# Another opening order in a differential-attention and soft-MoE layer on eight cores: the first projection's loads alone, head group 1 projected in heads 0 and 1

## Chip, cores and metric

One Trainium2 (trn2) chip, all 8 cores. Each core takes one of the 8 batch rows and runs the same program; nothing is exchanged between cores. The metric is the device time of the slowest core in microseconds (us).

## What is computed

```python
# X: (8, 512, 256); D = 256, H = 16 heads, dh = 16, value width 32
Q, K, V = proj(Wq), proj(Wk), proj(Wv)               # each (b, H, n, 32)
Q1, Q2 = jnp.split(Q, 2, axis=-1); K1, K2 = jnp.split(K, 2, axis=-1)
lam = jnp.exp(jnp.sum(lq1 * lk1, axis=-1)) - jnp.exp(jnp.sum(lq2 * lk2, axis=-1)) + 0.8
attn = softmax(causal(Q1 K1 / 4)) - lam * softmax(causal(Q2 K2 / 4))
O = attn @ V;  O = O / rms(O) * rms_scale * 0.2
x = layernorm(X + concat(O) @ Wo.T)
# then a soft mixture of 8 experts x 128 slots
xn, sn = rmsnorm(x), rmsnorm(slot_embeds)
logits = xn . sn;  dispatch = softmax over tokens;  combine = softmax over slots
h = gelu(slots @ w1 + b1);  eo = h @ w2 + b2
x = layernorm(x + combine @ eo)
```

## The kernel before

Each engine has its own stream, written out in program order; semaphores tie the streams together. In the attention part all engines follow one list, `ORDER` (made by `attention_order`): each engine walks the list and acts on the steps that are its own. A step is (kind, a, b).

**Projection.** The 16 heads are 4 head groups (hg) of 4 heads. For one group, b = 0 makes Q and b = 1 makes K: `Q0`, `Q1`, `Q2`, `QK` are four matmuls of 256 columns in TensorE's stream (L500; each runs as two passes in the trace), `QH` is ScalarE's copy of the result's high part into `stage[n % 2]` (L739, n = 2 * hg + b), `QL` is VectorE's subtraction that gives the low part (L935, L938). SyncE (SP) then writes both parts to DRAM (`qk_scr`, L452, 256 KB each) and, after the group's b = 1, reads them back in another layout into `q_stack[hg % 2]` and `k_stack[hg % 2]` (`load_stack`, L442, eight DMAs and 1.5 MB a group). q_stack's loads wait until the write of stage 0 has landed, k_stack's until that of stage 1 has. ScalarE's `QH` of n waits until the write of n - 2 has landed (`stage_out`).

**Scores.** Head h has six units (`S_UNITS`). `S` is TensorE's matmul (L527), three units ahead of the others; `E` is VectorE's mask and row maximum (L973) and ScalarE's exp (L756). `CR`, `CW`, `CD` of head h come in head h + 1 (VectorE L984, L989, L995, GpSimd L856, L860), the transposes `T` and their copies `TE` (L764, L980) in heads h + 2 and following, `PW`/`PV` once a group. The first `S` of a group waits for all its stack loads (`stack_in`).

**The order around the change.** Before: group 0's steps, `SS` (sums of squares of the slots, VectorE), group 1's steps, `V`/`VE` (values), `NS` and `SN`/`SE` (slots normed and transposed), then the scores; group 2's projections lie in heads 1 and 2, group 3's in heads 3 and 4 (`QH` and `QL` two and more units after `QK`, so in the head that follows). `LD` and `LA` (lambda) lie in head 0.

**Queues.** SP's queue carries the first part of w_qk (256 KB), the rest of it (768 KB), the mask (256 KB), the stage writes and the stack loads. Behind group 1's stack loads (L457) it issues the late loads, 4.3 MB: w_o, rms_col, head_mean, x, gamma, b1, b2 (1 MB), and w1 and w2 of expert 0 (1 MB each). ScalarE's queue carries x_t (512 KB), w_v (512 KB), slot (1 MB), slot_gamma (128 KB), ident (64 KB) and, behind `staged >= 2`, lam_in (512 KB). A DMA-issuing instruction stands in its engine's stream, so what is behind it on that engine waits for it.

Of the kernel before, what the change touches and what calls it, by code (L numbers as in the profile page):

```python
# [29 lines left out]
P = 128  # L30
NT, DC, HG, HC = N // P, D // P, HD // P, HID // P
# [31 lines left out]

SN_PIECES = 4
P_SLOTS, AT_SLOTS = 3, 8
W_SLOTS, W_EARLY, W_STACKS = 5, 1, 3

# [5 lines left out]
def attention_order():  # L74

    first, second = ([(kind, hg, b) for b in range(2) for kind in ("Q0", "Q1", "Q2", "QK", "QH", "QL")] for hg in range(2))
    order = first + [("SS", 0, 0)] + second + [(kind, j, 0) for j in range(NT) for kind in ("V", "VE")]
    order += [("NS", 0, 0)] + [(kind, n // 2, n % 2) for n in range(SN_PIECES) for kind in ("SN", "SE")]
    slots = {}

    def at(h, u, *step):
        slots.setdefault((h + u // NU, u % NU), []).append(step)

    for h in range(H):
        for u, (make, take) in enumerate(((12, 14), (13, 16), (16, 17))):
            at(h + make // NU, make % NU, "T", h, u)
            at(h + take // NU, take % NU, "TE", h, u)
        at(h + 1, 1, "CR", h, 0)
        at(h + 1, 2, "CW", h, 0)
        at(h + 1, 5, "CD", h, 0)  # L100
    at(0, 2, "LD", 0, 0)
    at(0, 4, "LA", 0, 0)
    for n in range(SN_PIECES):
        at(H // 2 + 2 * n, 3, "NH", n, 0)
        at(H // 2 + 2 * n + 1, 3, "NL", n, 0)
    for hg in range(2, HG):
        for b in range(2):
            for kind, u in (("Q0", 1), ("Q1", 2), ("Q2", 3), ("QK", 4), ("QH", 6), ("QL", 7)):
                at(2 * hg - 3 + b, u, kind, hg, b)
    for hg in range(HG - 2):  # L110

        for k, j in enumerate(PV_ORDER):
            if k == 0:
                at(GH * hg + 6 + k, 0, "PW", hg, j)
            at(GH * hg + 6 + k, 3 if k == 0 else 0, "PV", hg, j)
        h = GH * hg + 6 + NT - 1
        for step, u in (("OC", 3), ("OS", 4), ("MS", 8), ("MR", 11), ("RW", 14), ("RT", 16), ("RX", 17)):
            at(h + u // NU, u % NU, step, hg, 0)

    for k, j in enumerate(PV_ORDER):  # L120
        if k == 0:
            at(H - 2, 0, "PW", HG - 2, j)
        at(H - 2 + k // 2, 1 + k % 2 * 2, "PV", HG - 2, j)

    scores = [("S", h, u) for h in range(H) for u in range(NU)]
    order += scores[:S_AHEAD]
    for n, (_, h, u) in enumerate(scores):
        order += scores[n + S_AHEAD:n + S_AHEAD + 1] + [("E", h, u)] + slots.pop((h, u), [])

    a, b, p, q = H - 2, H - 1, HG - 2, HG - 1  # L130
    assert set(step for steps in slots.values() for step in steps) == {
        (kind, h, u) for h in (a, b) for u in range(NTU) for kind in ("T", "TE")} | {
        (kind, b, 0) for kind in ("CR", "CW", "CD")}
    return order + [
        ("WR", 0, 0), ("WR", 1, 0), ("CR", b, 0), ("T", a, 0), ("CW", b, 0), ("T", a, 1), ("OC", p, 0), ("TE", a, 0),
        ("CD", b, 0), ("TE", a, 1), ("T", a, 2), ("TE", a, 2), ("OS", p, 0), ("WR", 2, 0), ("T", b, 0), ("MS", p, 0),
        ("MR", p, 0), ("T", b, 1), ("TE", b, 0), ("TE", b, 1), ("T", b, 2), ("PW", q, 0), ("PV", q, 0), ("TE", b, 2),
        ("SQ", 0, 0), ("PV", q, 1), ("PV", q, 3), ("PV", q, 2), ("WR", 3, 0), ("WO", 0, 0), ("OC", q, 0), ("OS", q, 0),
        ("RW", p, 0), ("MS", q, 0), ("RT", p, 0), ("MR", q, 0), ("WO", 0, 1), ("RX", p, 0), ("RW", q, 0), ("RT", q, 0),
        ("WO", 1, 0), ("WO", 1, 1), ("RX", q, 0), ("WO", p, 0), ("WO", p, 1), ("WO", q, 0), ("WO", q, 1)]  # L140
# [20 lines left out]
def layer(nc, t, out):  # L161
    ctx = ExitStack()
    with ctx:
        def sem(name):
            return ctx.enter_context(nc.semaphore(name))
# [14 lines left out]
        ident = keep("ident", [P, P])  # L180
# [42 lines left out]
        x_t = keep("x_t", [P, DC, N])  # L223
        w_qk = keep("w_qk", [P, HG, 2, DC, P])
        w_v = keep("w_v", [P, DC, HD])
# [4 lines left out]
        k_stack = [keep(f"k_stack{k}", [P, GH, N], F32R) for k in range(2)]  # L230
# [9 lines left out]
        a = base  # L240
# [14 lines left out]
        at = stack_at  # L255
# [9 lines left out]
        at = after_at  # L265
# [64 lines left out]
        def s_seq(h, u):  # L330
            return NU * h + u

        (first_in, qk_in, v_in, mask_in, slot_in, lam_in_s, ident_in, late_in, b_in) = (sem(x) for x in (
            "first_in qk_in v_in mask_in slot_in lam_in_s ident_in late_in b_in").split())
        w_in = [sem(f"w_in{e}") for e in range(E)]
        (misc_ready, qk_hi, staged, scores_ready, masked, exp_done, combined, trans_ready, o_ready, o_copied,
         o_squared, ms_ready, inv_ready, wide_ready, dve_chain, pool_chain, slot_squares, slot_norms,
# [82 lines left out]
        with nc.Block() as block:  # L420

            @block.sync
            def _(sp):
                sp.dma_start(w_qk[:, 0], t["w_qk"][:, 0]).then_inc(first_in, 16)
                sp.dma_start(w_qk[:, 1:], t["w_qk"][:, 1:]).then_inc(qk_in, 16)
                sp.dma_start(mask[:], t["mask"]).then_inc(mask_in, 16)

                def load_stack(hg, b):
# [16 lines left out]
                for kind, a, b in ORDER:  # L445
# [8 lines left out]
                    if b == 1:  # L454
                        for k in range(2):
                            load_stack(a, k)
                    if (a, b) == (1, 1):  # L457

                        for dst, name, s in ((w_o, "w_o", late_in), (rms_col, "rms_col", late_in),
                                             (head_mean, "head_mean", late_in), (x_res, "x", late_in),  # L460
                                             (gamma, "gamma", late_in), (b1_sb, "b1", b_in), (b2_sb, "b2", b_in)):
                            sp.dma_start(dst[:], t[name]).then_inc(s, 16)
                        for e in range(W_EARLY):
                            sp.dma_start(w1_sb[e][:], t["w1"][e]).then_inc(w_in[e], 16)
                            sp.dma_start(w2_sb[e][:], t["w2"][e]).then_inc(w_in[e], 16)
# [17 lines left out]
            def _(pe):  # L483
                mm = nc.tensor.matmul

                for kind, a, b in ORDER:
# [5 lines left out]
                    if kind in Q_STEPS:  # L492

                        if (kind, a, b) == ("Q0", 0, 0):
                            pe.wait_ge(first_in, 32)
                        if (kind, a, b) == ("Q0", 1, 0):
                            pe.wait_ge(qk_in, 16)
                        step = Q_STEPS.index(kind)
# [223 lines left out]
            @block.scalar  # L722
            def _(act):
                ac = nc.scalar.activation
                for dst, name, s in ((x_t, "x_t", first_in), (w_v, "w_v", v_in), (slot_raw, "slot", slot_in),
                                     (slot_gamma, "slot_gamma", slot_in), (ident, "ident", ident_in)):
                    act.dma_start(dst[:], t[name]).then_inc(s, 16)
                for kind, a, b in ORDER:
                    if kind == "QH":
                        n, m = 2 * a + b, misc("QK", a, b)  # L730
                        if n == 2:

                            act.wait_ge(staged, 2)
                            act.dma_start(lam_in[:], t["lam_in"]).then_inc(lam_in_s, 16)
                        if n >= 2:
                            act.wait_ge(stage_out[n % 2], 32 * (n // 2))
                        act.wait_ge(misc_ready, m + 1)
# [454 lines left out]
```

## Time and profile before

| | us |
|---|---|
| median of 3 runs | 273.4 |
| lowest, highest | 272.77, 274.9 |
| span of the profiled execution, slowest core (core 0) | 271.9 |
| spans of the eight cores | 267.3 to 271.9 |

The profile is one execution, traced on all cores; the rows below are core 0's. The span runs from the first to the last instruction; the median of the runs is 1.5 us above it. Busy times are VectorE 208.3 us (77%), TensorE's matmuls 215.1 (79%), ScalarE 162.5 (60%) and GpSimd 92.7 (34%). PE is TensorE, DVE VectorE, ACT ScalarE, POOL GpSimd; SPq and ACTq are DMA issues by SyncE and ScalarE. In brackets behind an instruction stands how long its engine had been idle and what ended that.

### The profile page before, as it was taken

What the parts mean: (1) busy time and instruction counts of PE and PEld (TensorE: products, weight loads), DVE (VectorE), ACT (ScalarE), POOL (GpSimd) and SP (SyncE); (2) the same over time, 40 slices, a digit from 0 to 9 for tenths busy, and PEclk for the clock granted to TensorE, in tenths of its full rate; (3) what the DMA queues carried; (4) which work ended last, traced back from release to release, by engine and by line L of the source; (5) the groups of instructions that cost most, each with busy time, mean ns of one, the idle gap of its engine ahead of it and who ended that gap; (6) DMA issues with size and microseconds to landing.
All of it is one profiled execution on the core that took longest, in us unless ns stands there. A gap on an engine that the chain in (4) does not pass through costs nothing.

```text
span 271.9 us, 4068 instructions; the slowest of 8 cores (267.3 to 271.9 us)
## 1 busy us (share of the span) xinstructions
PE 215.1 (79%) x1320; PEld 168.5 (62%) x1320; DVE 208.3 (77%) x543; ACT 162.5 (60%) x455; POOL 92.7 (34%) x113
## 2 busy tenths in 40 slices
PE   0795548666787788579977985999899799999991
PEld 0662226444654545456645573768789799899990
DVE  2163269886899999898993238595699999999966
ACT  1013357776899898589874104584856399795200
POOL 5027002221444638663666008000000009286004
PEclk9998865999779989675996896899999999999997
DMA  6979879986941900000079900000008768100002
GB/s 163 318 221 184 121 212 169 333 338 191 165 152 47 187 2 4 0 1 0 4 282 331 310 6 1 0 0 2 0 0 325 294 246 319 58 0 2 0 4 77
DMA packets 10966, 34.45 MB, mean 127 GB/s; under 512 B 1600, under 2 KB 2496, under 8 KB 8640
## 3 DMA queue, kind: packets, MB, share of 16 engines
q1 hardware_dynamic: 10080, 31.37, 40.7%
q10 hardware_dynamic: 864, 2.82, 3.2%
q8 instruction: 11, 0.18, 0.3%
q14 instruction: 11, 0.09, 0.1%
HBM read 29.46 MB, written 4.72 MB: 126 GB/s over the span
## 4 chain that ended last, share of the span: by engine, by line
DVE 39%; PE 28%; DMA 15%; ACT 10%; issue 4%; POOL 3%; SPq 0%; POOLq 0%; DVEq 0%; ACTq 0%
DMA qk_scr<-stage 8%; DVE psum L973 8%; ACT prob L756 6%; DVE prob L995 5%; DVE w_lo L1100 5%; DMA k_stack<-qk_scr 3%; DVE h_hi L1092 3%; DVE max_run L1104 3%; PE psum L542 3%; DMA x_t<-in_x_t 3%; PE psum L562 3%; PE psum L527 3%; DVE h_lo L1093 2%; POOL inv_rms L888 2%; PE psum L500 2%
## 5 line engine op out<-in xcount | busy, mean ns | idle before, releaser
L756 ACT ACTIVATE prob<-psum,neg_max 128x512 f32<-128x512 f32 (+3 forms) x128 | 66.7, 533 | 20.2 <-DVE neg_max L973 19.9
L527 PE MATMUL psum<-k_stack,q_stack 128*128 128x512 f32 (+3 forms) x128 | 48.0, 441 | 27.7 <-ACT prob L756 24.0
L973 DVE CUSTOM_DVE_ANT_0 psum<-psum,mask 128x512 f32<-128x512 f32 (+3 forms) x128 | 59.6, 509 | 8.4 <-PE psum L527 7.3
L527 PEld LDWEIGHTS psum<-k_stack,q_stack 128*128 128x128 f32 x128 | 26.1, 228 | 47.0 <-ACT prob L756 38.0
L856 POOL TENSOR_TENSOR prob<-prob,weight 128x128 f32<-128x128 f32 (+1 forms) x32 | 15.9, 516 | 64.6 <-DVE weight L989 64.6
L542 PE MATMUL psum<-ident,prob 128*128 128x128 f32 x160 | 30.1, 313 | 2.4 <-DVE prob L995 2.2
L672 PE MATMUL psum<-slots_t,w 128*128 128x128 f32 x256 | 30.0, 275 | 0.9 <-ACT slots_t L800 0.9
L672 PEld LDWEIGHTS psum<-slots_t,w 128*128 128x128 f32 x256 | 29.3, 192 | 1.2 <-issue 1.2
L995 DVE SCALAR_TENSOR_TENSOR prob<-prob,weight 128x512 f32<-128x512 f32 (+1 forms) x32 | 26.9, 879 | 0.0
L756 ACT ACTIVATION_READ_ACCUMULATOR prob<-psum,neg_max 128x1 f32 x128 | 26.8, 210 | 0.0
L500 PE MATMUL psum<-x_t,w_qk 128*128 128x256 f32 x64 | 19.8, 436 | 8.2 <-DMA x_t<-in_x_t 8.2
L542 PEld LDWEIGHTS psum<-ident,prob 128*128 128x128 f32 x160 | 22.2, 164 | 5.3 <-issue 2.4
L764 ACT ACTIVATE attn_t<-psum 128x512 f32<-128x512 f32 (+1 forms) x42 | 22.1, 529 | 5.2 <-PE psum L542 5.2
L828 ACT ACTIVATE w_hi<-w 128x1024 fp32r<-128x1024 f32 x16 | 16.1, 1057 | 9.6 <-PE psum L685 7.4
L1100 DVE TENSOR_TENSOR w_lo<-w,w_hi 128x1024 fp32r<-128x1024 f32 x16 | 21.4, 1381 | 0.3 <-ACT w_hi L828 0.3
L810 ACT ACTIVATE h_sb<-psum,b_sb 128x128 f32<-128x128 f32 x64 | 17.9, 373 | 5.5 <-PE psum L672 5.5
L500 PEld LDWEIGHTS psum<-x_t,w_qk 128*128 128x128 f32 x64 | 13.3, 223 | 10.0 <-DMA x_t<-in_x_t 8.2
L683 PE MATMUL psum<-w_hi,h_hi 128*128 128x256 f32 x64 | 18.7, 293 | 0.7 <-DVE h_lo L1093 0.6
L684 PE MATMUL psum<-w_lo,h_hi 128*128 128x256 f32 x64 | 18.1, 282 | 0.0
L685 PE MATMUL psum<-w_hi,h_lo 128*128 128x256 f32 x64 | 18.1, 282 | 0.0
L973 DVE DVE_READ_ACCUMULATOR2_ANT neg_max<- 128x1 f32 x128 | 17.6, 138 | 0.0
L860 POOL TENSOR_TENSOR prob<-prob 128x384 f32<-128x384 f32 x16 | 16.3, 1021 | 1.3
(136 smaller groups left out, 445.3 us busy)
## 6 DMA issues: line engine op xcount, KB each, us to landing
w<-in_w SPq DMA_DIRECT2D x16, 1024.0 KB, 8.8
qk_scr<-stage SPq DMA_DIRECT2D x16, 256.0 KB
q_stack<-qk_scr SPq DMA_DIRECT2D x8, 256.0 KB, 5.6
k_stack<-qk_scr SPq DMA_DIRECT2D x8, 256.0 KB, 6.8
slot_raw<-in_slot ACTq DMA_DIRECT2D x1, 1024.0 KB, 12.9
q_stack<-qk_scr SPq DMA_DIRECT2D x8, 128.0 KB, 4.7
k_stack<-qk_scr SPq DMA_DIRECT2D x8, 128.0 KB, 7.6
b_sb<-in_b SPq DMA_DIRECT2D x1, 1024.0 KB, 11.7
```

Of the source, the lines that this page charges most:

```text
L500: last = mm(misc_bank(n)[:, cols], w_qk[:, a, b, c, :], x_t[:, c, cols], start=c == 0, stop=c == DC - 1)
L527: last = mm(s_bank(n)[:, col:col + KEYS[qt]], q_stack[hg % 2][:, branch, a % GH, P * qt:P * qt + P], k_stack[hg % 2][:, a % GH, 0:KEYS[qt] ...
L542: last = nc.tensor.transpose(t_bank(n)[:, col + P * (qt - j):col + P * (qt - j) + P], prob[a % P_SLOTS][:, 0, P_COL[qt] + P * j:P_COL[qt] ...
L672: last = mm(h_bank(n)[:, S * q:S * q + S], w1_sb[k][:, c, P * hc:P * hc + P], slots_t[:, c, S * e:S * e + S], start=c == 0, stop=c == DC - 1)
L683: mm(eo_bank(e), hi, w2_hi[e % 2][:, hc, :], start=hc == 0, stop=False)
L684: mm(eo_bank(e), hi, w2_lo[k][:, hc, :], start=False, stop=False)
L685: last = mm(eo_bank(e), lo, w2_hi[e % 2][:, hc, :], start=False, stop=hc == HC - 1)
L756: last = ac(prob[a % P_SLOTS][:, branch, P_COL[qt]:P_COL[qt] + KEYS[qt]], s_bank(n)[:, col:col + KEYS[qt]], ACT.Exp, scale=-1.0, bias=neg_ ...
L764: ac(attn_t[a % AT_SLOTS][:, T_AT[b]:T_AT[b] + T_SIZE[b]], t_bank(n)[:, 0:T_SIZE[b]], ACT.Copy).then_inc(trans_free[n % 2], 1)
L973: last = v.tensor_tensor_reduce(out=piece, in0=piece, in1=mask[:, N - KEYS[qt]:], scale=1.0, scalar=HUGE, op0=ALU.add, op1=ALU.min, accum_ ...
L995: last = v.scalar_tensor_tensor(p1, p2, weight2[:, a, qt:qt + 1], p1, ALU.mult, ALU.add)
L1100: v.tensor_tensor(w2_lo[e % W_SLOTS][:, 4 * k:4 * k + 4, :], w2, w2_hi[e % 2][:, 4 * k:4 * k + 4, :].bitcast(F32), ALU.subtract).then_inc( ...
```

## The change

The first projection's operands are split in three loads of 256 KB (w_qk's group 0 and the second half of x_t on SP, the first half of x_t on ScalarE's queue). SP and ScalarE then wait until all three have landed before they issue anything else. On SP the mask follows; the rest of w_qk moves behind the stack loads of group 0. On ScalarE slot, w_v, slot_gamma, ident and lam_in follow, with slot ahead of w_v, and lam_in no longer waits for `staged`. TensorE runs eight matmuls on the zeroed k_stack, whose result nobody reads, before it waits for the first loads. Group 1's projections move from ahead of the scores into heads 0 and 1; those of groups 2 and 3 move one head later.

```diff
+WARM = 8
-    first, second = ([(kind, hg, b) for b in range(2) for kind in ("Q0", "Q1", "Q2", "QK", "QH", "QL")] for hg in range(2))
-    order = first + [("SS", 0, 0)] + second + [(kind, j, 0) for j in range(NT) for kind in ("V", "VE")]
+    order = [(kind, 0, b) for b in range(2) for kind in ("Q0", "Q1", "Q2", "QK", "QH", "QL")]
+    order += [("SS", 0, 0)] + [(kind, j, 0) for j in range(NT) for kind in ("V", "VE")]
...
-    for hg in range(2, HG):
+    for hg in range(1, HG):
         for b in range(2):
             for kind, u in (("Q0", 1), ("Q1", 2), ("Q2", 3), ("QK", 4), ("QH", 6), ("QL", 7)):
-                at(2 * hg - 3 + b, u, kind, hg, b)
+                at(2 * hg - 2 + b, u, kind, hg, b)
...
             def _(sp):
                 sp.dma_start(w_qk[:, 0], t["w_qk"][:, 0]).then_inc(first_in, 16)
-                sp.dma_start(w_qk[:, 1:], t["w_qk"][:, 1:]).then_inc(qk_in, 16)
+                sp.dma_start(x_t[:, 1], t["x_t"][:, 1]).then_inc(x_in, 16)
+                sp.wait_ge(first_in, 32)
+                sp.wait_ge(x_in, 16)
                 sp.dma_start(mask[:], t["mask"]).then_inc(mask_in, 16)
...
                     if b == 1:
                         for k in range(2):
                             load_stack(a, k)
+                    if (a, b) == (0, 1):
+                        sp.dma_start(w_qk[:, 1:], t["w_qk"][:, 1:]).then_inc(qk_in, 16)
...
                         if (kind, a, b) == ("Q0", 0, 0):
+
+                            pe.wait_ge(stacks_zero[1], 1)
+                            for _ in range(WARM):
+                                mm(psum[:, 0, :], k_stack[0][:, 0, 0:P], k_stack[0][:, 0, :], start=True, stop=True)
                             pe.wait_ge(first_in, 32)
+                            pe.wait_ge(x_in, 16)
...
             def _(act):
                 ac = nc.scalar.activation
-                for dst, name, s in ((x_t, "x_t", first_in), (w_v, "w_v", v_in), (slot_raw, "slot", slot_in),
-                                     (slot_gamma, "slot_gamma", slot_in), (ident, "ident", ident_in)):
+                act.dma_start(x_t[:, 0], t["x_t"][:, 0]).then_inc(first_in, 16)
+                act.wait_ge(first_in, 32)
+                act.wait_ge(x_in, 16)
+                for dst, name, s in ((slot_raw, "slot", slot_in), (w_v, "w_v", v_in),
+                                     (slot_gamma, "slot_gamma", slot_in), (ident, "ident", ident_in),
+                                     (lam_in, "lam_in", lam_in_s)):
                     act.dma_start(dst[:], t[name]).then_inc(s, 16)
                 for kind, a, b in ORDER:
                     if kind == "QH":
                         n, m = 2 * a + b, misc("QK", a, b)
-                        if n == 2:
-
-                            act.wait_ge(staged, 2)
-                            act.dma_start(lam_in[:], t["lam_in"]).then_inc(lam_in_s, 16)
```

## Rows read from the trace of the kernel before

**Rows 1.** The page: its first line, and busy tenths of the DMA engines in 40 slices
```profile
span 271.9 us, 4068 instructions; the slowest of 8 cores (267.3 to 271.9 us)
...
DMA  6979879986941900000079900000008768100002
```
**Rows 2.** Windows: stretch, its us, each engine's busy us, granted clock, DMA share, GB/s
```profile
8.00:12.00 4.00, 3.83 (x9) 3.11 (x10) 0.00 (x0) 0.01 (x1) 0.00 (x0) 1.00 1.03 308
14.00:24.00 10.00, 8.46 (x28) 4.79 (x26) 4.24 (x18) 1.09 (x2) 5.25 (x3) 1.00 0.83 219
...
88.00:97.00 9.00, 7.06 (x45) 4.46 (x44) 9.00 (x37) 8.26 (x30) 5.16 (x9) 0.84 0.86 153
```
**Rows 3.** The chain of waits: start us, us, what
```profile
0.74 7.39 DMA x_t<-in_x_t
8.17 5.70 PE psum L500 x16
...
15.30 8.73 DMA qk_scr<-stage
...
25.33 9.46 DMA k_stack<-qk_scr
...
50.29 14.20 DMA qk_scr<-stage
```
**Rows 4.** DMA issues of the first 60 us: KB each, us to landing
```profile
w_qk<-in_w_qk SPq DMA_DIRECT2D x1, 256.0 KB, 5.7
```
**Rows 5.** Timeline of the opening, ACT, DVE and PE: start us, us, instruction
```profile
2.15 0.98 ACTq L727 DMA_DIRECT2D slot_gamma<-in_slot_gamma  x1
...
3.83 1.28 ACT L739 ACT_TABLE_LOAD   x1 [3.83 <-issue]
...
11.99 0.60 ACT L739 ACTIVATE stage<-psum 128x512 fp32r<-128x512 f32 x1 [6.88 <-PE psum L500]
...
1.24 1.76 DVE L928 MEMSET k_stack<- 128x2048 f32 x1 [1.24 <-PEq L1187]
...
34.84 1.25 PE L527 MATMUL psum<-k_stack,q_stack 128*128 128x512 f32 x6 [3.53 <-DMA k_stack<-qk_scr]
```
**Rows 6.** Line L527, TensorE: duration ns min/median/max
```profile
L527 PE MATMUL psum<-k_stack,q_stack x128: 218/423/925, 34.8 to 136.1; 128*128 128x512 f32 x32, 128*128 128x384 f32 x32, 128*128 128x128 f32 x32, 128*128 128x256 f32 x32
```
**Rows 7.** Timeline of SP's queue
```profile
19.08 1.75 SPq L442 DMA_DIRECT2D q_stack<-qk_scr  x4
24.04 1.72 SPq L442 DMA_DIRECT2D k_stack<-qk_scr  x4
...
36.99 1.73 SPq L442 DMA_DIRECT2D q_stack<-qk_scr  x4
39.82 1.72 SPq L442 DMA_DIRECT2D k_stack<-qk_scr  x4
...
85.99 1.72 SPq L442 DMA_DIRECT2D q_stack<-qk_scr  x4
87.81 1.79 SPq L442 DMA_DIRECT2D k_stack<-qk_scr  x4
```
**Rows 8.** Timeline of VectorE: the reciprocal of CR, heads 0 to 4 and 6
```profile
43.30 0.17 DVE L984 RECIPROCAL inv_sum<-row_sum 128x4 f32<-128x4 f32 x1
...
48.69 0.17 DVE L984 RECIPROCAL inv_sum<-row_sum 128x4 f32<-128x4 f32 x1
...
55.76 0.17 DVE L984 RECIPROCAL inv_sum<-row_sum 128x4 f32<-128x4 f32 x1
...
62.85 0.17 DVE L984 RECIPROCAL inv_sum<-row_sum 128x4 f32<-128x4 f32 x1
...
71.35 0.17 DVE L984 RECIPROCAL inv_sum<-row_sum 128x4 f32<-128x4 f32 x1
...
83.98 0.17 DVE L984 RECIPROCAL inv_sum<-row_sum 128x4 f32<-128x4 f32 x1
```
**Rows 9.** Timeline of ScalarE: the stage copy of group 3
```profile
64.52 0.60 ACT L739 ACTIVATE stage<-psum 128x512 fp32r<-128x512 f32 x1 [1.30 <-DMA qk_scr<-stage]
```

More of the change, by code:

```diff
@@ L331, in s_seq @@
             return NU * h + u
-        (first_in, qk_in, v_in, mask_in, slot_in, lam_in_s, ident_in, late_in, b_in) = (sem(x) for x in (
-            "first_in qk_in v_in mask_in slot_in lam_in_s ident_in late_in b_in").split())
+        (first_in, x_in, qk_in, v_in, mask_in, slot_in, lam_in_s, ident_in, late_in, b_in) = (sem(x) for x in (
+            "first_in x_in qk_in v_in mask_in slot_in lam_in_s ident_in late_in b_in").split())
         w_in = [sem(f"w_in{e}") for e in range(E)]
```

## The prediction

> **What bounds the kernel now.** The page's first lines come first: the slowest core, core 0, has a span of 271.9 us [rows 1]; all sums below are made against that execution. The runs' median is 273.4 us, 1.5 us above this span, so a difference worked out on the trace is added to 273.4. One per cent is 2.7 us, about what a measurement of this kernel can tell from no change.
>
> In the page's slices the DMA row is full from the start to about slice 12 (80 us) and then empty up to the weight loads [rows 1]: the opening and the first heads share their time with transfers, the later heads don't. The table of windows says what limits the steady heads: from 88 to 97 us VectorE is busy 9.00 us of 9, ScalarE 8.26 [rows 2]. So a delay of an early head isn't won back later, and work added to VectorE's or ScalarE's stream in a head costs time.
>
> The chain of waits gives the opening: the x_t load from 0.74 to 8.13, the sixteen matmul passes of head group 0 (L500) to 13.87, the second stage write from 15.30 to 24.03, the k_stack loads to 34.79 [rows 3]. Then scores start; call that moment S, 34.8 now.
>
> **The opening, part by part.** (a) First loads. Before, x_t (512 KB) shares the engines with all other loads. Now three pieces of 256 KB go alone. By the whole-load row (7.39 us for x_t) the upper bound is the same landing, 8.1; the lower one is the 256 KB w_qk load, 5.7 us among all the others [rows 4], 6.4 on the clock. I take 6.2, near the lower end, as 768 KB of transfer remains out of what was 3.5 MB in flight.
>
> (b) Warm-up. It can start when VectorE's k_stack memset ends, at 3.0 [rows 5]. Eight 512-column fp32r matmuls: the score matmuls of this shape and type last between 0.218 us and 0.925 us at the extremes over all column counts, with a median of 0.423 [rows 6]; that is 1.7 to 7.4 us. I take the median, 3.4 us, so it ends near 6.5 and costs about 0.3 us of the early landing. What it buys: the first eight passes of L500 lasted 3.8 us (8.17 to ScalarE's start at 11.99), the next eight 1.9 (to 13.87) [rows 3, 5], the ratio of the levels 1.2 and 2.4 GHz (the granted clock of the window from 8 to 12 us reads 1.00 all the same [rows 2], so I go by the durations). If all run at the second pace, TensorE has both projections at 6.5 + 3.8 = 10.3 instead of 13.9.
>
> (c) ScalarE takes some of this back. It waits for the first loads and then issues six DMAs, then loads its table, and only then can it make the first stage copy. An issue is some 0.43 us (four k_stack loads took 1.72 [rows 7]), slot_gamma's 0.98 [rows 5]; six are 3.1 us. With the table's 1.28 us: 6.2 + 3.1 + 1.3 = 10.6 for the first copy (11.99 before), which is later than its matmuls need (8.4). The second copy is at 11.3 (13.9 before), and the second part is staged and its write goes at 12.8 instead of 15.3. Gain 2.5 us. The row shows 1.28 us for the load with nothing of ScalarE behind it for 6.9 us, so it can't show a longer cost. The Trainium skill (ScalarE: Activation LUTs, What ACT_TABLE_LOAD costs) says that a drain follows the load and the two cost about 2.66 us. By that page this copy would start 1.4 us later, and the total would be 281.0 instead of the 279.6 below.
>
> (d) The stage writes. In the old kernel most loads had landed when the writes came. Now 2.5 MB (mask, slots, w_v, gamma, ident, lam_in) start at 6.2 and flow from about 8.2. At the 308 GB/s of the window from 8 to 12 us, 1.5 MB of them are through when the writes begin to move at 13.2. The other 1.0 MB, in ScalarE's queue, and the 1.05 MB of writes, in SP's, move at the 219 GB/s of the window from 14 to 24 us, where both queues were busy [rows 2]: 9 us. The second write lands at 22.2; before, k_stack, which waits for it, was issued at 24.04 [rows 7]. Bounds: 21.5 (the 2.5 us of (c) kept whole) and 24.
>
> (e) Stack loads. q_stack waits for the first write (19.08 before), now near 18.5, k_stack until 22.2. Together they are 1.5 MB. Undisturbed (head group 3, issued from 85.99 [rows 7]) they moved until 97: the window from 88 to 97 alone carries 153 GB/s, 1.4 of the 1.5 MB [rows 2]. That is 11 us: 18.5 + 11 = 29.5 at the earliest. By the old wait, k_stack's 10.75 us from issue (24.04 to 34.79) with 1 MB of writes behind it, it is 22.2 + 10.75 = 32.9. Now w_qk's 768 KB stand behind them. I take 30.8: **a gain of 4.0 us**. Bounds of S are 27.7 (q_stack earlier by the whole 2.5 us, then 11 us) and 34.8 (no gain). The slots, V and SN stay hidden: TensorE had done with them 3.53 us before the old scores [rows 5], at 31.3, and there the last V came behind group 1's second step, which is gone now; without it they end near 27.
>
> **What the heads pay.** (f) Group 1's two projection steps move from ahead of S into heads 0 and 1, and groups 2 and 3 go one head later; six heads instead of four carry a step. VectorE's row of CR (L984, one per head) gives the price: CR0 to CR1 without a step 5.39 us, CR1 to CR2 with one 7.07 [rows 8], since VectorE waits for ScalarE's copy and then subtracts. Two more steps: **+3.4 us**. Here the cover that the work had (transfer waits ahead of S) is gone.
>
> (g) Group 1's stacks. CR0 is S + 8.5, so the second step of group 1 (head 2, unit 1) is staged near S + 17.0 and its last write is issued by S + 17.9. q_stack follows at once; k_stack waits for the write, whose wait behind q_stack was 2.83 us before (36.99 to 39.82): S + 20.6. In the old kernel that pair was long ahead of head 4. Now head 4's scores, wanted by VectorE two reads ahead of CR3 (S + 8.5 + 3 x 7.1), about S + 28.4, have their stacks at S + 29 (11 us after q_stack) to S + 31.4 (10.75 us after k_stack). TensorE waits there, with the transposes of head 1 and PE's later scores queued behind it, and ScalarE's attn_t copies behind these. A stall of 1 to 3 us.
>
> (h) The late loads. Ordered on SP behind the k_stack of group 1, they were issued right behind the loads of 39.82 [rows 7]; now from S + 22.3 on. They are w_o to w2 of expert 0, 4.3 MB, on the very queue that carries the next stage write. In the old kernel, k_stack's issue at 39.82 was followed by the landing of group 2's first write at 64.5, 24.7 us later (the write had waited 14.20 us in the chain [rows 3]). ScalarE's copy for group 3 needs that stage buffer: it stood 1.30 us for it at 64.52, head 4 [rows 9]. The same 24.7 us from S + 20.6 give S + 45.3. The copy is now in head 5; with steps in every head it would come at S + 8.5 + 4 x 7.1 + 0.2 = S + 37.1. So ScalarE stands until S + 45.3, and everything behind it too. The stall (g) lies inside it: together **8.2 us, against 1.4 before (CR3 to CR4 took 8.50 us, not 7.1 [rows 8])**.
>
> After the copy all is as before: CR6 comes 45.3 + 19.46 - 5.5 = S + 59.3 where 19.46 is 83.98 - 64.52 and 5.5 the one head fewer that follows. Before, CR6 was 83.98 = S + 49.2. Sum: 3.4 + 8.2 - 1.4 = +10.2 us in the heads, 4.0 us less from the opening, **+6.2 us: 279.6 us**. One wait more: PW of head 6 needs the bank that the last step frees in the same head, 0 to 1 us; I take 0, since TensorE is waiting for ScalarE's exps there anyway.
>
> **Rivals.** A, *faster*: the stage write of group 2 isn't held by the late loads (other descriptors slip past them). Then only the head-4 stall stays, 1.1 us: 3.4 + 1.1 - 1.4 = +3.1, and with an opening gain of 4.0 to 7.1 the total is 269.4 to 272.5. It decides from an opening gain over 5.8 us. For it: the old late loads came 8 us ahead of the write; against it: the 14.20 us in the chain. B, *same*: the short ends meet. The scores start at 27.7, and group 1's k_stack takes the undisturbed 9.2 us (87.81 to 97) and not 10.75: the copy comes at S + 43.7, the heads pay 8.6, the opening gives 7.1, total 274.9. C, *worse*: the opening gains nothing, because the loads released at 6.2 take the writes' share: the scores start at 34.8, total 273.4 + 10.2 = 283.6. For it: bytes moved decide, and the idle 2 us after the first loads is lost; of the bytes only w_qk's 768 KB are spared. D, *the warm-up delays*: the eight matmuls run 7.4 us, all like the slowest, and end at 10.4; the projections end at 14.2 and the second copy comes at the old time: this is C by another way, 283.6, and I count it there.
>
> **Chances.** Forecast as worked out, 0.62; C or near it 0.15; B 0.13; A 0.10. Slower by over 1% 0.76, within 1% 0.15, faster 0.09. The range reaches from B to just short of C: 274.5 to 283.0.
>
> **What the new profile would show.** TensorE's L500 near 6.5 and ScalarE's first copy near 10.6 (a, b, c); k_stack's issue near 22 and scores near 30.8 (d, e); CR0 to CR1 near 7.1 (f); TensorE standing for k_stack before head 4's scores (g); ScalarE's longest wait before a stage copy, 5 us or more, with the stage write as releaser, in head 5 (h). Wrong would be: no such wait at (h), or scores before 27.

## The result, and the profile after

| | before | after |
|---|---|---|
| median of four runs, us | 273.73 | 286.62 |
| lowest, highest | 272.77, 274.9 | 285.35, 287.26 |
| span of the slowest core, us | 271.9 (core 0) | 285.3 (core 7) |
| ratio | | 1.0438, 95% interval 1.0385 to 1.0491 |

The kernel became slower by 12.9 us between the medians. Some runs of any kernel here fall in a slower state of the chip, and as ratios leave these out and medians don't, the two can differ a little (1.044 here, 1.047 between the medians). The sign and the two waits in the heads were forecast. The size was not: 6.2 us was forecast, and 286.6 lies above the range. The gain of 4.0 us in the opening, which the forecast counts on, did not come.

The page after, its first lines; below the busy tenths are the granted clock and the DMA engines:

```profile
span 285.3 us, 4088 instructions; the slowest of 8 cores (277.6 to 285.3 us)
...
PEclk9957857866675888568688689689999999999998
DMA  5579912399969685000005980000004939300002
```

Where [rows 1] had a DMA row full from the start, the new one has a hole in slices 6 to 8 (35 to 57 us): group 1's transfers are missing there and come later.

The opening of core 7, timelines of ScalarE, SP, VectorE, GpSimd and TensorE (start us, us, instruction, in brackets idle time and what ended it):

```profile
7.51 0.37 ACTq L742 DMA_DIRECT2D slot_raw<-in_slot  x1
...
8.87 1.85 ACTq L742 DMA_DIRECT2D ident<-in_ident  x1
10.76 0.50 ACTq L742 DMA_DIRECT2D lam_in<-in_lam_in  x1
11.28 1.28 ACT L750 ACT_TABLE_LOAD   x1 [11.28 <-issue]
12.58 1.09 ACT L750 ACTIVATE stage<-psum 128x512 fp32r<-128x512 f32 x2
...
13.20 3.08 SPq L456 DMA_DIRECT2D qk_scr<-stage  x4
21.57 1.75 SPq L446 DMA_DIRECT2D q_stack<-qk_scr  x4
24.53 1.72 SPq L446 DMA_DIRECT2D k_stack<-qk_scr  x4
...
22.36 5.19 DVE L962 TENSOR_SCALAR slot_sq<-slot_sq 128x8 f32<-128x8 f32 x1 [1.83 <-POOL slot_sq L858]
...
22.28 3.51 POOL L859 MEMSET q_stack<- 128x4096 f32 x1
...
25.73 1.80 POOL L860 MEMSET k_stack<- 128x2048 f32 x1
...
3.06 3.46 PE L504 MATMUL psum<-k_stack 128*128 128x512 f32 x8 [3.06 <-DVE k_stack L939]
7.57 3.69 PE L511 MATMUL psum<-x_t,w_qk 128*128 128x256 f32 x16 [1.06 <-DMA x_t<-in_x_t]
...
36.07 1.80 PE L538 MATMUL psum<-k_stack,q_stack 128*128 128x512 f32 x6 [2.54 <-DMA k_stack<-qk_scr]
```

The warm-up takes 3.46 us, and all sixteen passes then run at the upper pace on this core, 3.69 us where they took 5.70 on the old core 0 [rows 3]; on cores 1, 5 and 6 they take 4.8 to 5.6. Of this the stage copies see little: ScalarE is issuing DMAs until 11.26, and the table load follows. k_stack is issued at 24.53 (24.04 on the old core 0 [rows 7]; on core 7 the old kernel's was 27.13), and the scores start at 36.07. In the old kernel core 7 started them at 35.96, so k_stack comes 2.6 us sooner there and its loads take the gain back.

The heads of core 7, VectorE's CR0 to CR6, and the two waits in them:

```profile
44.60 0.17 DVE L995 RECIPROCAL inv_sum<-row_sum 128x4 f32<-128x4 f32 x1
51.63 0.17 DVE L995 RECIPROCAL inv_sum<-row_sum 128x4 f32<-128x4 f32 x1
58.70 0.18 DVE L995 RECIPROCAL inv_sum<-row_sum 128x4 f32<-128x4 f32 x1
73.24 0.17 DVE L995 RECIPROCAL inv_sum<-row_sum 128x4 f32<-128x4 f32 x1
80.85 0.17 DVE L995 RECIPROCAL inv_sum<-row_sum 128x4 f32<-128x4 f32 x1
90.42 0.17 DVE L995 RECIPROCAL inv_sum<-row_sum 128x4 f32<-128x4 f32 x1
97.53 0.16 DVE L995 RECIPROCAL inv_sum<-row_sum 128x4 f32<-128x4 f32 x1
...
70.51 0.80 PE L538 MATMUL psum<-k_stack,q_stack 128*128 128x512 f32 x1 [8.18 <-DMA k_stack<-qk_scr]
...
83.55 0.60 ACT L750 ACTIVATE stage<-psum 128x512 fp32r<-128x512 f32 x1 [2.34 <-DMA qk_scr<-stage]
```

Answering [rows 8]: CR0 to CR1 is 7.03 us (5.39 before). CR2 to CR3 is 14.54: TensorE stood 8.18 us for group 1's k_stack ahead of head 4. CR4 to CR5 is 9.57: ScalarE stood 2.34 us for the stage write before its copy of group 3, the answer to [rows 9]. The chain of waits has the same two places:

```profile
53.23 5.88 DMA qk_scr<-stage
65.77 17.76 DMA qk_scr<-stage
```

Ledger in us, each entry the middle value (median) of the eight cores of one profile. "Forecast" is the term of the prediction that answers it.

| | before | after | difference | forecast |
|---|---|---|---|---|
| scores start | 35.0 | 34.0 | -1.0 | -4.0 |
| CR0 to CR2 | 12.5 | 14.1 | +1.6 | +1.7 |
| CR2 to CR3 | 7.1 | 13.3 | +6.2 | } |
| CR3 to CR4 | 8.3 | 7.6 | -0.7 | } +6.8 together |
| CR4 to CR5 | 7.1 | 9.9 | +2.8 | } |
| CR5 to CR6 | 5.7 | 7.1 | +1.4 | +1.7 |
| CR15 to the end | 128.2 | 129.9 | +1.7 | 0 |

The differences add up to 12.0; the middle spans are 270.3 and 282.2.

The metric is the slowest core, and the forecast was worked out on the old core 0. From it to the new core 7 the span grows by 13.4 us: +1.2 to the start of the scores, +12.2 from CR0 to CR6 (+1.6, +7.5, -0.9, +2.4, +1.6 in the steps of the table), and nothing behind CR15 (130.7 and 130.4).

### The profile page after: what moved, and what is told of

Its sections match the earlier page's. It is cut to its first block, busy times and chain, and to the rows that moved or that the text cites. A ratio compares the mean times of both kernels' runs of the same rounds, so it can differ in the third digit from the quotient of the medians.

```text
span 285.3 us, 4088 instructions; the slowest of 8 cores (277.6 to 285.3 us)
## 1 busy us (share of the span) xinstructions
PE 228.3 (80%) x1328; PEld 177.8 (62%) x1328; DVE 213.3 (75%) x543; ACT 162.9 (57%) x455; POOL 92.5 (32%) x113
## 4 chain that ended last, share of the span: by engine, by line
DVE 32%; PE 27%; DMA 17%; ACT 13%; issue 4%; SPq 3%; POOL 2%; ACTq 1%; POOLq 0%; DVEq 0%
DMA qk_scr<-stage 11%; ACT prob L767 7%; DVE psum L984 5%; DVE w_lo L1111 5%; DVE prob L1006 4%; DMA k_stack<-qk_scr 4%; PE psum L573 3%; PE psum L538 3%; PE psum L553 3%; DVE h_hi L1103 3%; DVE max_run L1115 3%; DVE h_lo L1104 2%; DMA x_t<-in_x_t 2%; PE psum L608 2%; DVE logits L1134 2%
## 5 line engine op out<-in xcount | busy, mean ns | idle before, releaser
L538 PE MATMUL psum<-k_stack,q_stack 128*128 128x512 f32 (+3 forms) x128 | 51.7, 472 | 27.5 <-ACT prob L767 16.4
L538 PEld LDWEIGHTS psum<-k_stack,q_stack 128*128 128x128 f32 x128 | 28.4, 245 | 49.0 <-ACT prob L767 34.3
L553 PE MATMUL psum<-ident,prob 128*128 128x128 f32 x160 | 32.3, 331 | 2.2 <-DVE prob L1006 2.0
L767 ACT ACTIVATION_READ_ACCUMULATOR prob<-psum,neg_max 128x1 f32 x128 | 27.9, 218 | 0.0
L553 PEld LDWEIGHTS psum<-ident,prob 128*128 128x128 f32 x160 | 23.1, 169 | 5.8 <-issue 3.0
L1006 DVE SCALAR_TENSOR_TENSOR prob<-prob,weight 128x512 f32<-128x512 f32 (+1 forms) x32 | 26.1, 855 | 0.0
L511 PE MATMUL psum<-x_t,w_qk 128*128 128x256 f32 x64 | 23.9, 484 | 1.1 <-DMA x_t<-in_x_t 1.1
L871 POOL TENSOR_TENSOR prob<-prob 128x384 f32<-128x384 f32 x16 | 16.3, 1021 | 1.3
L573 PE MATMUL psum<-attn_t,v_sb 128*32 128x256 f32 (+2 forms) x160 | 15.9, 500 | 0.2 <-DVE stage L949 0.2
```

The lines of the kernel that those rows point to most:

```text
L511: last = mm(misc_bank(n)[:, cols], w_qk[:, a, b, c, :], x_t[:, c, cols], start=c == 0, stop=c == DC - 1)
L538: last = mm(s_bank(n)[:, col:col + KEYS[qt]], q_stack[hg % 2][:, branch, a % GH, P * qt:P * qt + P], k_stack[hg % 2][:, a % GH, 0:KEYS[qt] ...
L553: last = nc.tensor.transpose(t_bank(n)[:, col + P * (qt - j):col + P * (qt - j) + P], prob[a % P_SLOTS][:, 0, P_COL[qt] + P * j:P_COL[qt] ...
L573: last = mm(o_bank[DV * k:DV * k + DV, begin:end], v_sb[:, b, DV * h:DV * h + DV], attn_t[h % AT_SLOTS][:, T_COL[b] + begin - P * b:T_COL[ ...
L767: last = ac(prob[a % P_SLOTS][:, branch, P_COL[qt]:P_COL[qt] + KEYS[qt]], s_bank(n)[:, col:col + KEYS[qt]], ACT.Exp, scale=-1.0, bias=neg_ ...
L1006: last = v.scalar_tensor_tensor(p1, p2, weight2[:, a, qt:qt + 1], p1, ALU.mult, ALU.add)
```

## The experiments

Ratios are to the old kernel on the same chip, with their 95% intervals. The last three columns are the middle of the cores of one profile. The kernels ran on several chips, so two rows of the table are best compared by their ratios. `preload` and `quiet2` ran once each and have no ratio.

| kernel | median us | ratio | scores start | CR2-CR3 | CR4-CR5 |
|---|---|---|---|---|---|
| no_warm | 283.5 | 1.038 (1.032, 1.044) | 34.8 | 13.4 | 10.0 |
| old_loads | 284.2 | 1.042 (1.034, 1.049) | 33.4 | 14.2 | 9.8 |
| old_order | 276.0 | 1.012 (1.004, 1.019) | 36.7 | 7.1 | 7.1 |
| loads_only | 277.9 | 1.014 (1.007, 1.021) | 36.1 | 7.1 | 7.1 |
| before_warm | 273.5 | 1.001 (0.997, 1.005) | 33.5 | 7.1 | 7.1 |
| late_moved | 282.6 | 1.034 (1.028, 1.041) | 33.7 | 12.6 | 7.1 |
| late_nowarm | 280.5 | 1.026 (1.020, 1.033) | 33.4 | 12.0 | 7.1 |
| group1_early | 282.5 | 1.037 (1.027, 1.046) | 34.5 | 12.0 | 9.9 |
| half_step | 279.0 | 1.020 (1.014, 1.027) | 36.3 | 7.1 | 10.5 |
| before_late | 273.6 | 1.000 (0.996, 1.004) | 34.2 | 7.1 | 7.1 |
| memset_early | 284.0 | 1.037 (1.031, 1.043) | 34.3 | 12.9 | 10.1 |
| quiet | 295.5 | 1.083 (1.073, 1.093) | 45.0 | 14.1 | 10.2 |
| after_again | 285.3 | 1.042 (1.035, 1.049) | 34.1 | 13.1 | 10.1 |

**The order or the loads?** Each half of the change alone.

`old_order`, from the changed kernel:

```diff
-    order += [("SS", 0, 0)] + [(kind, j, 0) for j in range(NT) for kind in ("V", "VE")]
+    order = first + [("SS", 0, 0)] + second + [(kind, j, 0) for j in range(NT) for kind in ("V", "VE")]
...
-    for hg in range(1, HG):
+    for hg in range(2, HG):
-                at(2 * hg - 2 + b, u, kind, hg, b)
+                at(2 * hg - 3 + b, u, kind, hg, b)
...
                 sp.wait_ge(x_in, 16)
+                sp.dma_start(w_qk[:, 1:], t["w_qk"][:, 1:]).then_inc(qk_in, 16)
```

> The new loads and the warm-up alone: group 1's projection stands ahead of the scores again, groups 2 and 3 in heads 1 to 4 as in the old kernel, and w_qk's rest is issued on SP right behind the first three loads. Theory (the loss is in the heads): the heads cost what they cost before, and the opening gives at most what it gave in the changed kernel (0 to 2 us); 272 to 275 us. Rival (the opening itself loses): with the loads held back until the first three landed, the scores start later than in the old kernel; 276 us or more.

`old_loads`, from the old kernel: the new list of steps, and lam_in behind ident.

> The new order alone: all loads are issued at once as in the old kernel (w_qk's rest too), with lam_in behind ident at the start of ScalarE's queue (its old place would now stand behind the step that reads it), no warm-up; group 1's projection lies in heads 0 and 1, groups 2 and 3 one head later. Theory (the loss is in the heads): the heads lose 10 to 11.5 us as in the changed kernel; the scores may start a little earlier than in the old one, since group 1's stage writes no longer stand behind the k_stack loads: 281 to 286 us. Rival: the held-back loads are what hurts, and this one stays within 2 us of the old kernel.

`loads_only` is `old_order` with `WARM = 0`.

> The old order with the new loads, without the warm-up (WARM = 0): the kernel old_order less its eight matmuls. old_order was 2.5 us slower than the old kernel, with its scores at 36.7 us (median of cores) against 35.0. Theory (two separate losses): the held-back loads alone cost some 1 us at the end (scores near 37, 274.5 us), the low clock the rest; all cores near 0.9. Rival (the loads alone cost all): 276 us with clocks near 0.9.

The order alone costs 4.2%, the loads alone 1.4%. So nearly all of the loss is the order's, and both expectations on the heads held. The time of old_order, 276.0, lies over the 272 to 275 expected, and what its rival named came: the scores start later, at 36.7. The loads alone are a loss too, 1.4% or 3.8 us where 1 us was expected. Of this 1.1 us is the later start (36.1 and not 35.0); the rest is not assigned. Holding loads back buys 1.6 us for the first matmul (7.2 against 8.8). The wait for the second write takes that back, as k_stack is issued at 25.3, and at 25.4 in the old kernel, and from there to the scores it is 10.8 us and not 8.9. On cores 0, 2, 4 and 5 of loads_only the last 0.6 to 0.9 us of this are the slots' transposes, which end after k_stack has landed. In the new order the scores start at 33.4 with the old loads and at 34.8 with the new (no_warm): there too the held-back loads are worth less than nothing. The order itself moves the scores 1.6 us forward.

**The late loads.** `late_moved`:

```diff
+                    if (a, b) == (HG - 1, 1):
+
+                        for dst, name, s in ((w_o, "w_o", late_in), (rms_col, "rms_col", late_in),
...
                     if b == 1:
                         for k in range(2):
                             load_stack(a, k)
-                    if (a, b) == (1, 1):
-
-                        for dst, name, s in ((w_o, "w_o", late_in), (rms_col, "rms_col", late_in),
...
```

> The changed kernel with one thing moved: SP issues the late loads (w_o to expert 0's w2, 4.3 MB) behind the stage writes of group 3, ahead of that group's stack loads, and no longer behind group 1's stack loads. Theory (queue): the late loads hold group 2's stage write in SP's queue, and ScalarE's copy of group 3 stands for it. With them gone from there, the copy in head 5 comes without a wait; the stall for group 1's stacks in head 4 stays. CR3 to CR5 then takes 14.2 us or so instead of 17.2 in the changed kernel, and the time is 283.5 us or a little less. Rival (chain): the two stalls are one chain from the write of group 1, and ScalarE would have stood as long anyway: no change, 286.6 us. Rival (clock): the granted TensorE clock in the heads sets the loss, not the queue: no change of the CR distances either.

`late_nowarm` is the same with `WARM = 0`.

> late_moved without the warm-up (late loads behind group 3's stage writes, WARM = 0). Theory (the two effects add): no_warm's 283.5 us less the 2.8 us that the copy in head 5 stood, 280.7 us, with all cores near 0.9 in clock. Rival (late_moved's gain was its higher clock and nothing else): 283 us.

CR3 to CR5 of late_moved's core 3:

```profile
70.61 0.17 DVE L995 RECIPROCAL inv_sum<-row_sum 128x4 f32<-128x4 f32 x1
78.20 0.17 DVE L995 RECIPROCAL inv_sum<-row_sum 128x4 f32<-128x4 f32 x1
85.33 0.17 DVE L995 RECIPROCAL inv_sum<-row_sum 128x4 f32<-128x4 f32 x1
```

CR4 to CR5 is 7.1 us on every core in both, and the stall in head 4 stays, as the queue theory has it. From no_warm to late_nowarm the time falls by 3.0 us (ratios 1.038 and 1.026). The two rivals fall.

`before_late` is the same move in the old kernel.

> The old kernel with the late loads moved behind the stage writes of group 3, ahead of that group's stack loads (nothing else). In the old kernel ScalarE's copy in head 4 stands up to 3 us for the write behind them (CR3 to CR4 is 8.3 us in the middle of the cores, 7.1 to 10.1). Theory (queue): CR3 to CR4 is 7.1 on every core, the time falls by 1 to 1.5 us, to 272 us. Rival: the delay turns up again at the next wait (the late loads now ahead of group 3's stack loads): no change, 273.3 us.

Its CR3 to CR4 is 7.1 us on every core (7.1 to 10.1 before):

```profile
62.58 0.17 DVE L984 RECIPROCAL inv_sum<-row_sum 128x4 f32<-128x4 f32 x1
69.67 0.17 DVE L984 RECIPROCAL inv_sum<-row_sum 128x4 f32<-128x4 f32 x1
```

The time doesn't change all the same (ratio 1.000, twelve runs). The stall was of another size on each core, and the time is that of the slowest core; where the 1.2 us that the middle of the cores gained went was not settled.

**The stall in head 4.** `group1_early` (WARM = 0):

```diff
+                if (hg, b) == (1, 1):
+                    at(0, u + 4, kind, hg, b)
+                else:
+                    at(2 * hg - 2 + b, u, kind, hg, b)
```

> The changed kernel without the warm-up (compare with no_warm, 283.5 us), with group 1's second projection step four units after its first (its matmuls in heads 0 and 1, its copy and subtraction in head 1), no longer six; groups 2 and 3 stay. Theory (the head-4 stall is a late write): the second step is staged some 5 us earlier, so group 1's stacks and the late loads behind them come 5 us earlier. CR2 to CR3 falls from 13.4 to about 9, the wait for the copy of group 3 stays of the order of 3 us, and the time is 278 to 280 us. Rival (bandwidth: stacks and late loads take what they take from the start of group 0's transfers on): CR3 comes no earlier than 69 us, 283 us.

The step came two units sooner, which is 2 us and not the 5 expected: a slip in counting, since u + 4 in head 0 lies two units ahead of u in head 1. k_stack of group 1 is issued at S + 20.7 and no longer S + 23.0, where S is again the start of the scores, and CR2 to CR3 fell by 1.4 us. The time can't be told from no_warm's (ratios 1.037 and 1.038, on two chips). The direction in the trace speaks for the late write, the size is small. `half_step` moves it a whole head (WARM = 0). It puts the Q step ahead of the scores again and, not shown here, issues w_qk's rest right behind the first three loads:

```diff
+    order += [("SS", 0, 0)] + [(kind, 1, 0) for kind in ("Q0", "Q1", "Q2", "QK", "QH", "QL")]
...
+                elif b == 1:
+                    at(0, u, kind, hg, b)
```

> The changed kernel without the warm-up (compare with no_warm, 283.5 us), with group 1's Q step ahead of the scores again and only its K step in head 0; groups 2 and 3 stay one head later, and w_qk's rest is issued right behind the first three loads, since it is read earlier. Theory (the stall in head 4 is group 1's K step coming too late): k_stack of group 1 is issued one head, 7 us, sooner, CR2 to CR3 is 7 to 8 us where no_warm has 13.4, one step price of 1.6 us is gone, and the late loads come 7 us sooner, so that the copy in head 5 stands for 0 to 2 us more or less than 2.8. Scores start 1 to 2 us later. 274 to 277 us. Rival (the stacks are held by bandwidth): CR2 to CR3 stays over 10 us, 280 us or more.

CR0 to CR5 of its slowest core, core 6:

```profile
46.09 0.17 DVE L997 RECIPROCAL inv_sum<-row_sum 128x4 f32<-128x4 f32 x1
53.13 0.17 DVE L997 RECIPROCAL inv_sum<-row_sum 128x4 f32<-128x4 f32 x1
58.56 0.16 DVE L997 RECIPROCAL inv_sum<-row_sum 128x4 f32<-128x4 f32 x1
65.65 0.17 DVE L997 RECIPROCAL inv_sum<-row_sum 128x4 f32<-128x4 f32 x1
72.75 0.17 DVE L997 RECIPROCAL inv_sum<-row_sum 128x4 f32<-128x4 f32 x1
83.77 0.17 DVE L997 RECIPROCAL inv_sum<-row_sum 128x4 f32<-128x4 f32 x1
```

CR2 to CR3, third to fourth row, is 7.09 us: the stall of head 4 is gone. CR1 to CR2 is 5.43, so one step price is gone with it. The expected 274 to 277 us was missed by 2: ScalarE's wait in head 5 grew (CR4 to CR5 is 11.02 here, 10.5 in the middle), as the copy is now wanted sooner while its buffer comes free about 23 us after k_stack's issue as ever. When a stall in front goes, the next on the same queue shows.

**What keeps the opening from gaining.** `quiet` (WARM = 0) moves ScalarE's five loads behind its copies:

```diff
+                        if (a, b) == (0, 1):
+                            act.wait_ge(staged, 2)
+                            for dst, name, s in ((slot_raw, "slot", slot_in), (w_v, "w_v", v_in),
...
```

> The changed kernel without the warm-up (compare with no_warm), with ScalarE's five loads (slots, w_v, gamma, ident, lam_in) issued only behind its two stage copies of group 0, when the second part is staged. Theory (c and d of the forecast): without its DMA issues ahead of it the first copy comes at the end of its matmuls (near 10.9 without the warm-up), and without the loads beside them the four stage writes move at their own pace: k_stack is issued at 17 to 19 us and not at 24.4. The slots come later, so VectorE's and TensorE's work on them may then set the start of the scores (near 32 to 34 us). Rival (the write's own latency sets it): k_stack is issued at 22 or later although nothing else moves.

`quiet2` waits for `stage_out` of both stages in place of `staged`.

> As the kernel quiet (no warm-up), but ScalarE issues its five loads only when both stage writes of group 0 have landed. Only the start of k_stack's loads is to be read here; the slots and w_v come too late for the scores. Theory (contention): with nothing beside the writes, k_stack, issued at 27.6 in quiet and 24.8 in the changed kernel, is issued 4 to 6 us after the last stage write, at 19 to 21 us. Rival (latency of the write): 24 us or later all the same.

SP's queue in quiet (core 7) and, in the second fence, in quiet2 (core 5):

```profile
12.38 3.49 SPq L456 DMA_DIRECT2D qk_scr<-stage  x4
18.27 2.09 SPq L446 DMA_DIRECT2D q_stack<-qk_scr  x4
26.94 1.97 SPq L446 DMA_DIRECT2D k_stack<-qk_scr  x4
```

```profile
13.81 3.46 SPq L456 DMA_DIRECT2D qk_scr<-stage  x4
19.43 1.86 SPq L446 DMA_DIRECT2D q_stack<-qk_scr  x4
22.89 1.72 SPq L446 DMA_DIRECT2D k_stack<-qk_scr  x4
```

Quiet was expected to issue k_stack at 17 to 19 us and didn't keep the writes alone: its loads start at 14.33, before the second write has moved, and that write lands 11 us after SP's last issue (15.87 to 26.94). In quiet2 only q_stack's loads, in the same queue, go beside it, and it takes 5.6 us (17.27 to 22.89); in the changed kernel 8.2 (16.29 to 24.53). In the middle of the cores these are 5.8 and 8.0. So ScalarE's loads cost the write 2 to 3 us, which is contention as in step (d), and the rest is there without them. k_stack's issue at 22.9 (21.2 to 22.9 over the cores) lies between theory and rival, nearer to the theory's 21. Both kernels pay for the quiet with slots and w_v that come late (scores at 45 in quiet; quiet2's one run was 305.8 us).

`preload`:

```diff
                 act.dma_start(x_t[:, 0], t["x_t"][:, 0]).then_inc(first_in, 16)
+                act.wait_ge(stacks_zero[1], 1)
+                ac(last_rms[:, 0:1], k_stack[0][:, 0, 0:1].bitcast(F32), ACT.Copy)
```

> The changed kernel with a one-column copy on ScalarE (a column of the zeroed k_stack into a scratch column) behind its first DMA issue, so that the table is loaded before the first loads land. Theory (the table load stands in line): the first stage copy starts 1.3 us earlier against the issue of slot_raw than in the changed kernel (5.1 us there, 3.8 here), and no earlier, since the DMA issues stay. Rival: the copy waits for TensorE and stays where it was. The time changes by less than 1 us.

ScalarE's timeline in preload, core 7:

```profile
1.18 1.28 ACT L738 ACT_TABLE_LOAD   x1 [1.18 <-PEq L1200]
...
7.17 0.37 ACTq L744 DMA_DIRECT2D slot_raw<-in_slot  x1
...
9.98 0.78 ACTq L744 DMA_DIRECT2D lam_in<-in_lam_in  x1
10.81 0.60 ACT L752 ACTIVATE stage<-psum 128x512 fp32r<-128x512 f32 x1 [7.57 <-PE psum L511]
```

From slot_raw's issue to the first copy it is 3.64 us, where the changed kernel has 5.07: the table load stood in line, and the DMA issues still do. Nothing is won at the next link. SP's last write issue ends at 14.80 and no longer 16.29, but k_stack is issued at 24.37, against 24.53: the write's landing decides. The one run, 287.6 us, can't tell a change of 1 us.

`memset_early` (WARM = 0) puts GpSimd's two memsets ahead of its wait for the slots' squares. It also drops TensorE's wait for the zeroed k_stack, which had no use without the warm-up.

> The changed kernel without the warm-up (compare with no_warm, 283.5 us, scores at 34.8 us in the middle of the cores), with GpSimd's two memsets (q_stack and k_stack of group 1) ahead of its wait for the slots' squares and no longer beside VectorE's 8-column step. Theory (port): that step falls from 5.19 us to 0.2, the slots are ready 5 us sooner, and the scores start as soon as k_stack has landed: 0 to 1 us sooner, 282.5 to 283.5 us. Rival: the 5.19 us aren't GpSimd's doing, and the row stays at 5.19.

Its VectorE and TensorE on core 7:

```profile
22.34 0.17 DVE L961 TENSOR_SCALAR slot_sq<-slot_sq 128x8 f32<-128x8 f32 x1 [1.76 <-POOL slot_sq L859]
...
26.19 1.94 PE L526 MATMUL psum<-ident,slot_n 128*128 128x128 f32 x16
35.58 2.18 PE L537 MATMUL psum<-k_stack,q_stack 128*128 128x512 f32 x6 [7.45 <-DMA k_stack<-qk_scr]
```

The step is 0.17 us again on every core, the slots are done at 28.1, and TensorE stands 7.45 us for k_stack. On all eight cores k_stack is now what the scores wait for (4.9 to 8.6 us), and they start at 34.3 in the middle, 0.5 us sooner than in no_warm. The time is no better (ratios 1.037 and 1.038).

**The warm-up.** `no_warm` is `WARM = 0`.

> The changed kernel without the eight warm-up matmuls (WARM = 0). The changed kernel's cores show more stretches at a granted clock of 0.50 than the old one's (mean 0.82 to 0.83 on six cores against 0.87 to 0.93). Theory (warm-up unimportant): its first passes run at the lower level again, so the projections end up to 1.9 us later, but ScalarE's DMA issues and table load hide most of that; the time stays within 1 us of the changed kernel's, and the granted clock stays where it is. Rival (the warm-up sets the clock off): without it the mean clock is back at 0.90 and the time 1 to 3 us shorter.

`before_warm` puts the eight matmuls in the old kernel.

> The old kernel with one addition: TensorE runs the eight warm-up matmuls (on the zeroed k_stack, results unread) before it waits for the first loads. In the four runs of the kernel without them (no_warm) no core showed a mean granted clock under 0.85, in the changed kernel four to six of the eight did. Theory (the warm-up brings the low clock on): 2 to 6 cores show a mean granted clock near 0.83 and the time rises by 0 to 2 us, 273.5 to 275.5, although the first passes are faster. Rival (the clock goes with the new order or with the loads): all cores stay near 0.9, and the time falls by 0 to 1 us.

`after_again` is the changed kernel itself.

> The changed kernel itself, on the chip of the two others. Theory (the warm-up with the held-back loads brings low-clock cores on): four or more cores near 0.83 in most runs, and 2 to 3 us over no_warm's 283.5 us. Rival (chance between chips): clocks near 0.9 and 283 to 284 us.

Count a core of one run as low when its mean granted clock is under 0.85. The changed kernel has 20 such of 32 and, run again, 14 of 32; late_moved 8 of 32, old_order 18 of 32, preload 2 of 8, before_warm 10 of 96, four of them in a single run. Without the warm-up no_warm, loads_only, group1_early, memset_early, half_step, late_nowarm and quiet2 have none, but old_loads has 2 of 32 and quiet 10 of 32. So low cores come more often with the warm-up and the held-back loads together, less often with the warm-up alone, and also without it. From CR15 to the end a low core takes 129.3 to 131.8 us; the others mostly take 126.6 to 128.3, though the old core 0, at 0.899, took 130.7.

Between medians the warm-up costs 1.8 to 3.1 us in the changed kernel (285.3 and 286.6 against 283.5) and 2.1 with the late loads moved (282.6 against 280.5). These are runs on different chips, and the ratios (1.042 and 1.044 against 1.038; 1.034 against 1.026) have overlapping intervals, so a cost of 1 to 3 us is likely and not shown beyond doubt. In the old kernel the warm-up costs nothing, and old_order with it is no slower than loads_only without. Why the clock falls was not found.

## Why the prediction was right in sign and wrong in size

- **(a), (b) First loads and warm-up.** Nearly right: L500, now L511, at 7.1 in the middle of the cores (6.6 on the best, 7.7 on the last; 6.5 forecast), warm-up 3.46 us (3.4) on core 7. The higher pace came as forecast on five cores and in part on three. What (b) left out is the clock behind the opening: +1.7 us from CR15 to the end in the middle of the cores, where 0 was forecast, though nothing between the two slowest.
- **(c) ScalarE's issues and table.** The mechanism is shown by preload. The count was wrong: five issues stand behind the wait, not six, and on core 7 they took 3.75 us where 3.1 was put down for six. So the size was off on the slowest cores: first copy 12.6 on core 7 (10.8 on core 0; 10.6 forecast), since the loads landed at 7.5 and ident's issue alone took 1.85 us. No drain shows behind the table load: it ends at 12.56, and the copy begins at 12.58, so the 1.4 us that would have made 281.0 did not come.
- **(d), (e) Write and stack loads.** This is the step that failed, and the largest mis-sized term. The gain of 4.0 us at the start of the scores was 1.0 in the middle of the cores, 2.1 on core 0 and none on core 7 (35.96 before, 36.07 after). On core 7 the second write lands at 24.5, not 22.2: the four issues took until 16.3, and the write 8.2 us more, of which quiet2 puts 2 to 3 us down to the loads beside it. Then k_stack took 11.5 us from issue to scores (24.53 to 36.07), not 8.6: the old wait of 10.75 with something behind it was a better guide than the value taken between it and the undisturbed one. Why these loads take 10.5 us in the middle of the cores, 8.9 in the old kernel, was not found; w_qk's rest behind them can't be the whole reason, as loads_only has 10.8 without it, of which the slots are up to 0.9. Missing in (e) as well: VectorE's 5.19 us beside GpSimd's memset, so that on cores 0, 3, 4, 5 and 6 the slots end within 0.3 us of the scores' start (on cores 0 and 6 they, not k_stack, release it). Rival C, with 0.15, named the cause of the slow write, loads beside it, and a gain of nothing is near what came.
- **(f) Step price.** Nearly right: +1.6 and +1.4 where +3.4 was forecast for both.
- **(g) Stacks of group 1.** Right in place, wrong in size: 6.2 us instead of 1 to 3. q_stack's issue came at S + 17.8, as forecast; but k_stack's came 5.2 us behind it and not 2.8. The old 2.83 us was the distance of two writes that had long been queued; here the second is issued right ahead, and takes 5.9 us from its issue by the chain. k_stack was issued at S + 23.1 (20.6 forecast).
- **(h) Late loads.** Right, and shown by late_moved: the copy of group 3 came 23.7 us behind k_stack's issue in the middle (24.7 forecast), at S + 46.7 (45.3). On core 0, from which the rows were read, it came at S + 45.2 and CR6 at S + 59.2 (59.3). A wait of 5 us or more was expected at the copy; as (g) had taken more, 2.3 to 3.5 were left there.
- **The sum.** Of the 6.7 us missing, 3.0 are the opening in the middle of the cores, 1.1 the heads (terms added: +11.3 against +10.2), 1.7 the stretch behind CR15, and the small rest is not assigned. On the forecast's own ground, from the old core 0 to the new slowest core, 7.2 us are missing: 5.2 in the opening (+1.2 where -4.0 was forecast), 2.0 in the heads (+12.2 where +10.2 was) and nothing behind CR15. The opening is the largest part either way. The range stopped short of rival C's 283.6, which took the opening's gain as nothing and was the better forecast.

## What to carry to other kernels

Work in front of a bound stage, under transfers, costs little; the same work inside it is paid in full. Here moving two projection steps brought the scores 1.6 us forward and cost 3.0 us in the heads, before any wait. When a chain of DRAM writes and reads through one queue feeds later stages, moving its first link by one head moves every link behind it, and bulk loads ordered behind a link hold the next one: put them where the queue has slack before anything is moved. A wait measured between two transfers that were queued together says little of the same wait when the second is issued just ahead of it.

## What the runs showed of the hardware

- An 8-column VectorE step of 0.17 us lasted 5.19 us beside GpSimd's memsets of 3.51 and 1.80 us, and was 0.17 us again with these moved (memset_early).
- The last stage write of 256 KB, with only q_stack's loads behind it in its own queue, was seen as landed 5.4 to 5.9 us after the end of its issue (quiet2). With 2.2 MB of loads in the other queue it took 6.5 to 8.4 us in the changed kernel and 10.8 to 12.5 in quiet.
- ACT_TABLE_LOAD took 1.28 us, and where ScalarE's next ACTIVATE waited for nothing else it began 0.01 to 0.02 us behind it (seven of the eight loads of each core of the changed kernel's profile).
- Eight matmuls without use at 3 us, with the held-back loads, went with a lower granted clock on six of eight cores of the profile, and on all eight in one run of old_order. On core 7 the clock was 0.67 to 0.81 in the windows from 12 to 160 us; core 1, not low, had 0.83 to 0.95 in them but for 0.57 from 30 to 36.
